# Moving value blocks and one projection between the units of an interleaved attention

## The edit

The steps keep their code; only their places in the list change. In each group, `av` of row pair 0 does block 0 in unit 0 of the next group and blocks 1 and 2 in unit 1 (before: 0 and 1, then 2). `av` of row pair 1 does block 0 in unit 3, block 1 in unit 4 and blocks 2 and 3 in unit 5 (before: 0 and 1, then 2, then 3). In each batch the query projection goes from place 8 to 7, the end of its rotation from 9 to 8, and the transposes to tokens ahead of the second layernorm from 9 to 8.

```diff
@@ prepare1_steps
             return [(0, first[0]), (1, first[1]), (2, first[2]), (3, first[3]), (4, first[4]), (5, finish_rotations),
-                    (8, first[5]), (9, finish_rotations), (10, lambda: value1(b))]
+                    (7, first[5]), (8, finish_rotations), (10, lambda: value1(b))]
@@ route2
-            return [(9, lambda: tokens(1, "f", b)), (12, lambda: stat(1, "f", b)), (13, lambda: center(1, "f", b)),
+            return [(8, lambda: tokens(1, "f", b)), (12, lambda: stat(1, "f", b)), (13, lambda: center(1, "f", b)),
@@ attention1
                 if t == 0:
-                    av(G - 1, 0, 0, 2)
+                    av(G - 1, 0, 0, 1)
                     bv(G - 1, 0, 0)
                 elif t == 1:
-                    av(G - 1, 0, 2, 3)
+                    av(G - 1, 0, 1, 3)
                     bv(G - 1, 0, 1)
                 elif t == 2:
                     fold_in(G - 1, 0)
                     if G:
                         add("drain1", G=G - 1)
                 elif t == 3:
-                    av(G, 1, 0, 2)
+                    av(G, 1, 0, 1)
                     bv(G, 1, 0)
                 elif t == 4:
-                    av(G, 1, 2, 3)
+                    av(G, 1, 1, 2)
                     bv(G, 1, 1)
                 else:
-                    av(G, 1, 3, 4)
+                    av(G, 1, 2, 4)
                     fold_in(G, 1)
@@ placing the steps of a batch
-                    (behind if n in (1, 2, 5, 9) else at)(BATCH * b + n, f)
+                    (behind if n in (1, 2, 5, 8) else at)(BATCH * b + n, f)
```

## The computation

```python
q = apply_rotary(shape(x @ w_q.T)) / sqrt(8)
k = apply_rotary(shape(x @ w_k.T))
v = shape(x @ w_v.T)
rel = rel_emb[clip(pos[None, :] - pos[:, None], -32, 32) + 32]
scores = einsum('bhqd,bhkd->bhqk', q, k) + einsum('bhqd,qkd->bhqk', q, rel)
attn = softmax(where(causal, scores, -1e18))
ctx = einsum('bhqk,bhkd->bhqd', attn, v) + einsum('bhqk,qkd->bhqd', attn, rel)
out = ctx.transpose(0, 2, 1, 3).reshape(B, L, 128) @ w_o.T
x = x + ga * out          # then a layernorm and a router for the mixture of experts
```

## The kernel as it stood

| | us |
|---|---|
| median of 3 runs | 1927.04 |
| lowest and highest | 1922.98, 1927.19 |
| profiled execution, its own time | 1922.98 |
| its span in the trace | 1921.2 |
| TensorE matmuls busy in the span | 1731.9 (90%) |
| VectorE busy | 1151.9 (60%) |
| ScalarE busy | 708.0 (37%) |
| GpSimd busy | 784.0 (41%) |
| TensorE, chain that ended last | 66% |
| VectorE, the same chain | 18% |

### One profiled run, no edit

How to read it: one execution, slowest core, us unless ns; L and a number is a source line. 1 busy time by engine, 2 the same in 40 slices (tenths; PEclk the granted TensorE clock), 3 DMA queues, 4 the chain that set the end, 5 groups by cost and what they waited for, 6 DMA issues and landing times.

```text
span 1921.2 us, 76644 instructions
## 1 busy us (share of the span) xinstructions
PE 1731.9 (90%) x34928; PEld 1286.5 (67%) x34928; DVE 1151.9 (60%) x2281; ACT 708.0 (37%) x1073; POOL 784.0 (41%) x760
## 2 busy tenths in 40 slices
PE   6899999999999999798999989899899898878993
PEld 4667777777777767564562767677676676668883
DVE  4656666666787875667337655666666566544324
ACT  2333444344334333342430333343333343334341
POOL 2555646564646463324250403325232343015442
PEclk9999999999999999998999999999999999989997
DMA  9600000000000000300021123131321313025666
GB/s 306 203 2 2 2 2 2 2 2 2 2 2 2 2 2 2 111 1 1 1 67 19 40 61 77 40 87 46 84 73 43 85 44 84 20 66 179 205 205 185
DMA packets 81043, 113.48 MB, mean 59 GB/s; under 512 B 9485, under 2 KB 63505, under 8 KB 80288
## 3 DMA queue, kind: packets, MB, share of 16 engines
q1 hardware_dynamic: 71376, 97.16, 18.6%
q0 software_dynamic: 4544, 8.54, 1.3%
q10 hardware_dynamic: 4800, 2.89, 0.6%
HBM read 83.25 MB, written 45.68 MB: 67 GB/s over the span
## 4 chain that ended last, share of the span: by engine, by line
PE 66%; DVE 18%; issue 5%; ACT 4%; DMA 4%; POOL 2%; POOLq 0%; ACTq 0%; SPq 0%; DVEq 0%
PE psum L1189 63%; DVE colmax L1935 3%; DMA arena<-in_pack 3%; ACT prob L1664 3%; DVE colmax L2092 2%; DVE ctx_sum L1947 2%; DVE raw L1923 1%; DVE rowmax L1942 1%; PE psum L1544 1%; DVE arena L2028 1%; DVE rowmax L2100 1%; PE psum L1256 1%; ACT arena L1681 1%; PE psum L1264 1%; DVE prob L1987 1%
## 5 line engine op out<-in xcount | busy, mean ns | idle before, releaser
L1189 PE MATMUL psum<-arena 128*32 128x32 f32 (+8 forms) x10552 | 576.8, 247 | 43.9 <-issue 17.2
L1189 PEld LDWEIGHTS psum<-arena 128*32 128x32 f32 (+4 forms) x10552 | 453.5, 124 | 135.1 <-issue 61.0
L1681 ACT ACTIVATE arena<-psum 128x1024 f32<-128x1024 f32 (+1 forms) x192 | 169.4, 882 | 339.8 <-PE psum L1189 339.8
L1189 PE MATMUL psum<-neg_ident,rowmax 128*32 128x128 bf16 (+3 forms) x4352 | 208.2, 248 | 10.1 <-issue 8.4
L1935 DVE TENSOR_REDUCE colmax<-psum 128x512 bf16<-128x2048 f32 (+2 forms) x96 | 168.3, 1753 | 79.4 <-PE psum L1189 79.4
L2092 DVE TENSOR_REDUCE colmax<-psum 128x256 bf16<-128x768 f32 (+2 forms) x160 | 178.2, 1114 | 59.7 <-PE psum L1189 57.3
L1189 PE MATMUL psum<-prob,ffw 128*32 128x128 f32 x5120 | 201.5, 275 | 10.9 <-DVE rowmax L1942 9.6
L1696 ACT COPY ctx_sum<-psum 128x384 f32<-128x384 f32 x128 | 61.4, 479 | 378.4 <-PE psum L1189 330.8
L2330 POOL TENSOR_TENSOR arena<-ctx_sum 128x256 f32<-128x256 f32 x128 | 94.7, 740 | 228.5 <-DVE ctx_sum L1947 216.9
L2100 DVE TENSOR_REDUCE rowmax<-psum 128x2 bf16<-128x256 f32 (+1 forms) x192 | 97.9, 510 | 145.8 <-PE psum L1189 145.7
L1664 ACT ACTIVATE prob<-psum 128x2048 f32<-128x2048 f32 (+3 forms) x128 | 158.6, 1239 | 26.3 <-PE psum L1189 25.8
(11 more groups left out here) (270 smaller groups left out, 2532.1 us busy)
## 6 DMA issues: line engine op xcount, KB each, us to landing
arena<-in_pack SPq DMA_DIRECT2D x39, 578.0 KB, 3.9
sent<-in_empty SPq DMA_DIRECT2D x9, 2112.0 KB, 35.9
arena<-qk_parts SPq DMA_DIRECT2D x96, 128.0 KB
q_copies<-arena SPq DMA_DIRECT2D x32, 256.0 KB, 3.9
prob<-q_copies SPq DMA_DIRECT2D x128, 64.0 KB, 3.5
qk_parts<-arena SPq DMA_DIRECT2D x16, 384.0 KB, 3.7
arena<-sent SPq DMA_DIRECT2D x39, 132.0 KB, 3.3
ffw<-in_L_w SPq DMA_DIRECT2D x1, 2048.0 KB, 9.3
```

The lines of the kernel that those rows point to most:

```text
L1189: return pe.matmul(o, lhsT, rhs, start=start, stop=stop, skip_group_check=True)
L1681: act.activation(probs_of(i)[:, :, h0 * P:(h0 + nh) * P], slot(n)[:, 0:(i + 1) * W].rearrange("p (j c) -> p j c", c=W), ACT.Exp, scale=HD1 ...
```

## A guess before measuring

The prediction took TensorE, busy about 90% of the second attention, as the bound. It summed 1927 us base, 5 us for the projection's wait and 0 for the value split to 1932 us, range 1920 to 1942 us.

## Measured

The edit cost 0.52% of the run time.

The changed kernel took 1934.78 us as the median of 8 runs (1931.86 to 1940.35), and the kernel before, run beside it, 1924.15 us (1920.44 to 1927.19). The ratio is 1.0052 with a 95% interval of 1.0035 to 1.0068: about 10 us slower (0.0052 x 1924.15).

What follows compares the result with a forecast made beforehand.

Steps and rivals of the forecast that it cites:

- TensorE bounds the stage, and only its waits can be gained: Second attention: TensorE busy about 90%; gain limited to its waits, 19.2 us for column maxima plus a few us.
- The new split of the value blocks comes to nothing: Second attention: about -1 us per batch in units 1 and 4, +1 in 0 and 3; zero, plus or minus 6.
- The projection can't start until finish1 is drained, about 1.0 us in each of six batches: Place 7: projection and finish1 share the auxiliary bank, so TensorE waits for VectorE's drain, some 6 us in all.
- The longer unit covers other waits, so take one off: Unit at place 7: one us off the some 6 us of new idle time, for waits the longer unit covers.
- The work now stands where the maxima are late, and most of the 19 us goes: Strongest other side, second attention: nearly all 19 us maxima wait goes against 5 us new; about 1915 us (faster: 0.22).

## Looking back

### Why the forecast had the mechanism right and the size too small

**The main cause.** The change put the query projection of the next batch into the unit in which finish1 of the batch before already stood. Both write the one auxiliary PSUM bank, so TensorE, which was busy in 89% of the second attention, stood still until VectorE had read finish1 out. The trace of the changed kernel shows it six times, 0.84 us each, 5.1 us of the loss of about 10. With the three step moves alone (projection, end of its rotation, token transposes; value blocks split as before) the kernel took 1929.98 us against 1921.32 us (ratio 1.0041, 1.0028 to 1.0055); with the whole change kept except that finish1, and with it the token transposes that read its result, stand one unit further on, 1923.80 us (1.0012, 0.9998 to 1.0026); and with none of the change but finish1 moved onto the projection's old place, 1932.78 us (1.0052, 1.0032 to 1.0071). Taken away, the meeting takes most of the loss with it. Made in another place without the change it brings the same six waits, 5.1 us, and a loss of the same size, of which 2.4 us are something else: waits for maxima in the unit that gave finish1 away.

**"TensorE bounds the stage, and only its waits can be gained": right.** Its busy time over the whole span hardly moved (1731.9 and 1728.0 us), and the changes of the time were found in its waits.

**"The new split of the value blocks comes to nothing": right, and for the reason given.** The forecast was that a covered wait in one unit is paid for in another. With the new split alone the kernel took 1922.41 us against 1921.32 us (ratio 0.9998, 0.9985 to 1.0012). The waits for column maxima fell from 5.9 to 2.3 us at the places that got a block (1, 13, 19) and rose from 9.4 to 15.8 us at those that lost one (6, 18, 21); all together they went from 19.2 to 20.9 us. Where the block left, a wait was already standing, so what was taken from the filler was added to it. Each side is smaller than the 8 us that the forecast gave it (1 us in each of eight batches); it is their balance that came out as forecast.

**"The projection can't start until finish1 is drained, about 1.0 us in each of six batches": right.** The recorded wait is 0.84 us. The cost in time is a little more: with the projection alone moved, unit 7, the one in which finish1 and the projection then met, grew by 1.91 us as the mean of batches 1 to 6, of which 0.96 us is the projection itself (1333.04 - 1332.08, from its start to that of the next matmul in the changed kernel's timeline), leaving 0.95 us. Part of the rest is a lost overlap: before the change the group of matmuls that ends with finish1 began at 1327.12 us of the trace and had 1.79 us, to 1328.91, while the next had begun at 1328.75; with a wait behind finish1 nothing overlaps its end. The Trainium skill, page "TensorE: Matmul & The Clock Gate", section "Step-by-step: what each phase is for", says that the end of one matmul overlaps the beginning of the next; by that rule, the 0.16 us of overlap here agrees, though the ends of matmuls in this trace are modelled.

**"The longer unit covers other waits, so take one off": this step failed.** The sum of the forecast was 6 - 1 = 5 us; the moves alone cost 7.9 us and the whole change about 10 us. Two things were missed.

- Nothing was covered in unit 7 of batches 1 to 6: it had finish1 in it, and the trace of the kernel before has no wait for maxima there.
- Batch 0 was left out, as it has no finish1. But at place 7 of batch 0 stands another write of the same bank, a step that turns gains; with the change it waits 0.73 us for ScalarE to read the projection out. Units 7 to 9 of batch 0 took 10.55 us after the change and 9.18 us before.

A third cost threatens such a move and does not arise in this change: the unit that the projection left becomes too short to cover its neighbours. With the projection alone moved this showed as 3.6 us of waits for exponentials in unit 9 (0.4 us before), up to 0.47 us each, and the kernel took 1932.09 us (ratio 1.0051). The token transposes, moved into that gap by the change, keep them at 0.5 us.

The lengths of units 7 to 9, in one profiled execution of each kernel, bear this out only roughly. With the three moves they give 1.11 us more in each of batches 1 to 6, 1.49 us in batch 0 and 0.49 us less in batch 7, together 7.7 us, against 7.9 us measured. For the projection alone the same sum is 1.43 x 6 + 1.50 - 0.57 = 9.5 us, against 9.8 us. With finish1 moved onto the projection's old place it is 1.24 x 6 - 0.01 - 0.17 = 7.3 us (5.1 us of waits for the read-out, 2.4 us for maxima), and the measured 10 us has an interval of 6 to 14 us. For the whole change it is 0.77 x 6 + 1.37 - 0.76 = 5.2 us against about 10, because the new split shortens the same units by 2.3 us and lengthens others; against the split alone it is 7.5 us. Unit 10 is outside these sums. Over the eight batches it took 2.6 us more with the three moves and 4.7 us more with the whole change; 2.3 and 2.6 us of that is idle time for which the trace names no releaser. So the sums show where the waits lie, and they don't show that they hold all of the loss.

**"The work now stands where the maxima are late, and most of the 19 us goes": did not happen.** The waits for maxima were 21.2 us after the change and 19.2 us before: the units that gave blocks away had waits of their own.

**How near the forecast came, and by what luck.** The forecast of 1932 us lies 2.8 us below the measured 1934.78 us, but its change was 5 us and the measured one about 10. It added its 5 us to 1927.04 us, the median of three runs of the kernel before; over eight runs that median is 1924.15 us, and from there the same sum gives 1929 us. That the time came out so near is in part this luck of the base.

**What stays open.** The whole change measured about 2 us more than its moves alone, which the intervals don't separate. In the second attention TensorE also has 31 to 38 us of idle time without a releaser in each of the seven profiled executions, in pieces of up to 2.9 us. Some stand at the same place in all seven: unit 10 of batch 5 has 0.86 us of it in the kernel before and 1.07 to 2.56 us in the six others. No run here told what they are.

### What to carry to other kernels

Before moving a step earlier in an interleaved schedule, list what else in its new unit writes the same single-buffered PSUM bank: two writes of one bank, one right behind the other in the queue of the engine that bounds the stage, make it wait for the whole read-out between them (0.84 us each time here), as no filler stands between them. Look at the first and the last batch too, where other steps may stand at the same place. And moving filler between units gains only if the unit that gives it has slack; three of the places here had none, and their 9.4 us of waits grew to 15.8 us. So sort the waits by place in the period before choosing where to take it from.

### What the runs showed of the hardware

The wait was the same in all meetings of the four kernels that have them: 0.84 or 0.85 us, 24 times, whether finish1 stood behind value blocks in unit 7 or behind a fold in unit 8, and VectorE had been idle for 0.74 to 2.39 us ahead of it in the timelines read. So it is no queue on VectorE but the chain itself: the 0.75 us of the read-out of 128x512, and about 0.1 us around it (0.04 us from the end of TensorE's work to its start, 0.06 us from its end to the next matmul). The Trainium skill, page "PSUM — Partial Sum Buffer", section "PSUM bank collisions raise a hardware error", asks for semaphores that guard PSUM by bank and quadrant, or more simply by the whole bank, and not by address; no run here tried the pair without its wait.
